# Dividing the probabilities inside the split instead of ahead of it

## The chip, the cores and the metric

The kernel runs on 1 core of a Trainium2 chip. The metric is the device time of one execution in microseconds. Five engines work beside each other, each through its own queue of instructions in order: TensorE (PE, matmuls), VectorE (DVE), ScalarE (ACT), GpSimd (POOL) and SyncE (SP, which issues the transfers). Semaphores written out by hand order the engines among each other.

## The reference, cut to what matters

The computation is one decoder layer over 16 sequences of 128 tokens and 256 features: attention with 16 heads of 128, a long convolution with gates, and a linear layer, each with a layer norm ahead and a residual. The change lies in the attention, in the row softmax:

```python
scores = jnp.einsum('bhqd,bhkd->bhqk', q, k) / jnp.sqrt(jnp.float32(D_HEAD))
probs = jax.nn.softmax(scores, axis=-1)
values = jnp.einsum('bhqk,bhkd->bhkd', probs, v)
```

The last line keeps `k` and sums over `q`: each key's value row is multiplied by the sum of that key's column of probabilities. So the kernel needs the column sums of the divided probabilities.

## The kernel before, in words

The 16 sequences are worked on in 4 groups of 4 sequences (`NB = 4`), and each group goes through 16 heads; head number n = 16 g + h runs from 0 to 63. A tile of 128 x 512 holds one head of the 4 sequences. Each engine has a loop over steps t = 0 to 15 of a group, written out by hand, in which the heads are staggered: in step t TensorE projects Q, K and V of head t, makes the scores of head t-1, the column sums of head t-2 and the output product of head t-3. Negative heads are those of the group before.

TensorE multiplies in a format with fewer mantissa bits (float32r). Where that would lose too much, an operand is split: ScalarE copies it to float32r (the high part), VectorE subtracts that from the original (the low part), and TensorE multiplies with both.

The path of one head's probabilities is: TensorE `scores` (L1175) into `bank_s`; VectorE `row_max` (L758); ScalarE `exps` (L551), four exponentials of 128 columns, one per sequence, which also give the row sums; VectorE `row_inverse` (L763), 128 x 4; VectorE `divide` (L769), which multiplies the whole tile `probs` by the inverse in place; ScalarE `probs_high` (L559), one copy of 512 columns; VectorE `probs_low` (L774), one subtraction of 512 columns; TensorE `column_sums` (L1184 with the high part, L1186 with the low part), which multiply by a matrix of ones; VectorE `weigh` (L782), which multiplies V by them; then ScalarE `vals_high` (L569), VectorE `vals_low` (L786) and TensorE's output product. `probs` is one buffer, so `exps` of the next head waits for `probs_low`. `probs_hi` and `probs_lo` have two buffers each.

In step t ScalarE's queue holds: high part of the values (t-3), save Q (t), `probs_high` (t-2), save K (t), `exps` (t-1), save V (t), and reads of the shared bank `bank_x` in fixed places. VectorE's holds: `weigh` (t-3), `row_inverse` and `divide` (t-2), `vals_low` (t-3), `probs_low` (t-2), `row_max` (t-1), then pieces of the layer norms, the gates and, in the first group, the weight preparation (`prep_low` L864, L868; `binarise` L883). In the first group GpSimd splits the Q and K weights of each head (`split_head`: `w_hi` L434, then `w_lo` L437); in all groups it makes products for the convolution (L461). After the last group comes a tail with its own order, in which the last three heads' column sums and output products are worked off and then the rest of the layer is done for the last group; there VectorE's queue holds `divide` of head 63 directly ahead of the normalisation L741.

Of the kernel before, what the change touches and what calls it, by code (L numbers as in the profile page):

```python
# [23 lines left out]
F32 = mybir.dt.float32  # L24
FR = mybir.dt.float32r
ALU = mybir.AluOpType
ACT = mybir.ActivationFunctionType
# [3 lines left out]
def decoder_layer(nc, x, ctx_in, w_qkv, w_o, ssm, skip, w_lin, bias, out):  # L31
    P = 128
    NSEQ, SEQ, DM = x.shape
    HD = P
    HEADS = w_o.shape[0] // HD
    PAIRS = HEADS // 2
    KC = DM // P
    NB = 4
# [45 lines left out]
    def runs(kind, h):  # L84

        return kind != "first" or h >= 0

    ctx = ExitStack()
    with ctx:
        def sb(name, shape, dt=F32):  # L90
            return ctx.enter_context(nc.sbuf_tensor(name, [P] + shape, dt))
# [4 lines left out]
        def sem(name):  # L96
            return ctx.enter_context(nc.semaphore(name))
# [25 lines left out]
        probs = sb("probs", [NB, SEQ])  # L123
        neg_max = sb("neg_max", [2, NB])
        row_sum = sb("row_sum", [2, NB])
        row_inv = sb("row_inv", [2, NB])
        probs_hi = sb("probs_hi", [2, NB, SEQ], FR)
        probs_lo = sb("probs_lo", [2, NB, SEQ], FR)
# [74 lines left out]
        qk_ready = [sem("q_ready"), sem("k_ready")]  # L203
        scores_done, max_ready, probs_ready = sem("scores_done"), sem("max_ready"), sem("probs_ready")
        inv_ready, col_done = sem("inv_ready"), sem("col_done")
        divided, probs_hi_ready, probs_lo_ready = sem("divided"), sem("probs_hi_ready"), sem("probs_lo_ready")
        v_done, v_saved = sem("v_done"), sem("v_saved")
        vals_ready, vals_hi_ready, vals_lo_ready = sem("vals_ready"), sem("vals_hi_ready"), sem("vals_lo_ready")
        att_done, x2_summed = sem("att_done"), sem("x2_summed")
# [21 lines left out]
        def after(eng, signal, count):  # L231

            if not isinstance(count, int) or count > 0:
                eng.wait_ge(signal, count)
# [295 lines left out]
        def _(act):  # L530
# [23 lines left out]

            def probs_high(g, h):

                act.wait_ge(divided, g * HEADS + h + 1)
                after(act, col_done, g * HEADS + h - 1)
                nc.scalar.activation(probs_hi[:, h % 2], probs[:, :, :], ACT.Copy).then_inc(probs_hi_ready, 1)  # L559

            def save_v(g, h):
                act.wait_ge(v_done, g * HEADS + h + 1)
# [159 lines left out]
        def _(dve):  # L722
# [38 lines left out]
            def row_inverse(g, h):  # L761
                dve.wait_ge(probs_ready, g * HEADS + h + 1)
                nc.vector.reciprocal(row_inv[:, h % 2], row_sum[:, h % 2]).then_inc(inv_ready, 1)  # L763

            def divide(g, h):

                dve.wait_ge(inv_ready, g * HEADS + h + 1)
                inv = row_inv[:, h % 2].rearrange("p (b k) -> p b k", k=1).to_broadcast([P, NB, SEQ])
                nc.vector.tensor_tensor(probs[:, :, :], probs[:, :, :], inv, ALU.mult).then_inc(divided, 1)  # L769

            def probs_low(g, h):

                dve.wait_ge(probs_hi_ready, g * HEADS + h + 1)
                nc.vector.tensor_tensor(probs_lo[:, h % 2], probs[:, :, :], probs_hi[:, h % 2].bitcast(F32),  # L774
                                        ALU.subtract).then_inc(probs_lo_ready, 1)

            def weigh(g, h):

                dve.wait_ge(v_saved, g * HEADS + h + 1)
                dve.wait_ge(col_done, g * HEADS + h + 1)  # L780
                v = v_sb[:, h % VBUF]
                nc.vector.tensor_tensor(v, bank_c[:, :], v, ALU.mult).then_inc(vals_ready, 1)  # L782
# [37 lines left out]
            def sum_x2(p, s, tail=False):  # L820

                if s == 0:
                    dve.wait_ge(x2_loaded, 16 * (p + 1))
                if tail:
                    dve.wait_ge(att_done, END - 3 * (1 - s))
                elif s == 0:
                    dve.wait_ge(att_done, (p + 1) * HEADS)
                t = x2[:, 2 * s:2 * s + 2].rearrange("p b n -> p (b n)")
                nc.vector.tensor_tensor(t, bank_o[s][:, :], t, ALU.add).then_inc(x2_summed, 1)
# [9 lines left out]
            def read_bank(kind, g, at):  # L839

                what, s = USES[kind].get(at, ("", 0))
                if what == "lin_w":
                    dve.wait_ge(x_hi_ready, 1)
                    nc.vector.tensor_tensor(lin_lo[:, :, :].rearrange("p c n -> p (c n)"), bank_x[:, :],
                                            lin_hi[:, :, :].rearrange("p c n -> p (c n)").bitcast(F32),
                                            ALU.subtract).then_inc(x_read, 1)
                if what == "ln3":
                    half = slice(2 * s * P, (2 * s + 2) * P)
                    dve.wait_ge(x_hi_ready, 1 + 2 * (g - 1) + s + 1)
                    nc.vector.tensor_tensor(ln3_lo[:, :, half], bank_x[:, :].rearrange("p (c t) -> p c t", c=KC),  # L850
                                            ln3_hi[:, :, half].bitcast(F32), ALU.subtract).then_inc(x_read, 1)
                if what not in ("back", "lin"):
                    return
                if what == "lin":
                    dve.wait_ge(y_biased, 2 * (g - 1) + s + 1)
                dve.wait_ge(x_written, bank_turn(kind, g, (what, s)))
                t = (y if what == "lin" else x2)[:, 2 * s:2 * s + 2].rearrange("p b n -> p (b n)")
                nc.vector.tensor_tensor(t, bank_x[:, :], t, ALU.add).then_inc(x_read, 1)
# [31 lines left out]
            def group(kind, g, last):  # L890
                for t in range(HEADS):
                    if runs(kind, t - 3):
                        weigh(g, t - 3)
                    if runs(kind, t - 2):
                        row_inverse(g, t - 2)
                        divide(g, t - 2)
                    if kind != "first":
                        if t == 3:
                            sum_x2(g - 1, 0)
                            sum_x2(g - 1, 1)  # L900
                        if t > 0:
                            read_bank(kind, g, (t - 1, 3))
                        for piece in MIX_GAP.get(t, ()):
                            mixing_piece(kind, g, piece)
                        if t == 13:
                            ln_normalise(2, g - 1, x2, 1)
                    read_bank(kind, g, (t, 0))
                    if runs(kind, t - 3):
                        vals_low(g, t - 3)
                    if runs(kind, t - 2):  # L910
                        probs_low(g, t - 2)
                    read_bank(kind, g, (t, 1))
                    if runs(kind, t - 1):
                        row_max(g, t - 1)
                    if t == HEADS - 1 and not last:
                        xT_low(g + 1)
                    read_bank(kind, g, (t, 2))
                    if kind == "first":
                        if t % 2 == 0 and 2 <= t // 2 + 1 < PAIRS:
                            prep_low(t // 2 + 1)  # L920
                        if t in (3, 5):
                            binarise(t // 2 - 1)
                        if t in (13, 14):
                            ln1_moments(g + 1, t - 13)
                    else:
                        if t == 2 and not last:
                            ln1_moments(g + 1, 0)
                            ln1_moments(g + 1, 1)
                        if t == 3:
                            x2_moments(g - 1, 0)  # L930
                            x2_moments(g - 1, 1)
                        if t == 4:
                            ln_normalise(1, g - 1, x2, 0)
                            ln_normalise(1, g - 1, x2, 1)
                        for piece in MIX.get(t, ()):
                            mixing_piece(kind, g, piece)
                        if t == 11:
                            x3_moments(kind, g, 0)
                        if t == 12:
                            x3_moments(kind, g, 1)  # L940
                            ln_normalise(2, g - 1, x2, 0)
                    if t == 14 and not last:
                        if kind != "first":
                            dve.wait_ge(x_written, bank_turn(kind, g, ("ln3", 1)))
                        ln_normalise(0, g + 1, x_in, 0)
                        ln_normalise(0, g + 1, x_in, 1)

            def tail(g):
# [68 lines left out]
                    nc.vector.tensor_tensor(o[:, 6], o[:, 6], o[:, 7], ALU.add).then_inc(tail_pair, 1)  # L1017

                row_inverse(g, -2)
                divide(g, -2)  # L1020
                sum_x2(g - 1, 0, True)
                weigh(g, -3)
                probs_low(g, -2)
# [2 lines left out]
                x2_moments(g - 1, 0)  # L1026
                weigh(g, -2)
                row_inverse(g, -1)
                divide(g, -1)
                ln_normalise(1, g - 1, x2, 0)  # L1030
                probs_low(g, -1)
                vals_low(g, -2)
# [411 lines left out]
```

## Time and profile before

| | us |
|---|---|
| median of 3 runs | 550.8 (550.7 to 550.82) |
| profiled execution | 550.96 |
| its span | 549.2 |
| PE busy | 542.5 |
| DVE busy | 386.6 |
| ACT busy | 331.6 |
| POOL busy | 133.3 |

The span runs from the first to the last instruction of the profiled execution; the time of an execution is about 1.8 us longer. In the tables of the profile L12 is line 12 of the kernel, `out<-in` names what an instruction writes and reads, and `xN` how many there were. Matmuls are pipelined, so one starts before the one ahead has ended.

### The profile page before, as it was taken

The page shows a single profiled execution, that of the slowest core. Times are in us where ns is not written, and L with a number is a line of the kernel's source. Part 1 is how long each engine was busy: PE and PEld are TensorE (multiplying, and loading weights), DVE is VectorE, ACT ScalarE, POOL GpSimd, SP SyncE. Part 2 cuts the span into 40 slices and gives each one's busy share as a digit, 9 for nine tenths or more (in the row PEclk, how much of TensorE's full clock was granted, in tenths as well). Part 3 has the DMA queues.
Part 4 walks back from the last instruction along what each step waited for, and adds up shares of the span by engine and source line. Part 5 has one row for each costly group of instructions (what it writes and reads, how often), then busy time and mean ns, then how long its engine had stood idle before and what let it go on. Part 6 is the DMA issues. An engine that isn't in the chain of part 4 may idle for free.

```text
span 549.2 us, 9828 instructions
## 1 busy us (share of the span) xinstructions
PE 542.5 (99%) x3457; PEld 487.3 (89%) x3457; DVE 386.6 (70%) x722; ACT 331.6 (60%) x972; POOL 133.3 (24%) x199
## 2 busy tenths in 40 slices
PE   8999999999999999999999999999999999999997
PEld 6888888898888888889888888899988889999996
DVE  5688666664767888654486899764457788863787
ACT  3777666666656665556566665655665666555623
POOL 4543385242110003523020002612201000352201
PEclk9999999999999999999999999999999999999999
DMA  7999473213122232116112232123212214225001
GB/s 244 287 341 353 140 217 137 78 38 116 40 78 77 99 95 77 40 39 192 64 53 78 77 116 78 38 78 115 78 40 78 76 39 145 89 78 154 0 2 39
DMA packets 46562, 57.70 MB, mean 105 GB/s; under 512 B 3473, under 2 KB 31537, under 8 KB 46385
## 3 DMA queue, kind: packets, MB, share of 16 engines
q1 hardware_dynamic: 46512, 57.07, 32.0%
q8 instruction: 28, 0.46, 0.4%
q14 instruction: 22, 0.17, 0.1%
HBM read 46.55 MB, written 12.61 MB: 108 GB/s over the span
## 4 chain that ended last, share of the span: by engine, by line
PE 92%; DVE 4%; ACT 2%; issue 1%; DMA 1%; POOL 0%; DVEq 0%; ACTq 0%
PE bank_s L1175 10%; PE bank_q L1089 5%; PE bank_v L1089 5%; PE bank_q L1087 5%; PE bank_o L1087 5%; PE bank_o L1089 5%; PE bank_v L1087 5%; PE bank_q L1088 5%; PE bank_o L1088 5%; PE bank_v L1088 5%; PE bank_k L1087 5%; PE bank_k L1089 5%; PE bank_k L1088 5%; PE bank_x L1253 3%; PE bank_c L1184 3%; PE bank_c L1186 3%
## 5 line engine op out<-in xcount | busy, mean ns | idle before, releaser
L461 POOL TENSOR_TENSOR shared<-ctx_T 128x256 f32<-128x256 f32 (+7 forms) x128 | 67.5, 562 | 230.4 <-DVE ln L813 161.6
L551 ACT ACTIVATE probs<-bank_s,neg_max 128x128 f32<-128x128 f32 x256 | 90.7, 369 | 53.7 <-DVE neg_max L758 53.6
L782 DVE TENSOR_TENSOR v_sb<-bank_c,v_sb 128x512 f32<-128x512 f32 x64 | 44.2, 691 | 61.3 <-PE bank_c L1186 60.1
L774 DVE TENSOR_TENSOR probs_lo<-probs,probs_hi 128x512 fp32r<-128x512 f32 x64 | 50.6, 790 | 35.3 <-ACT probs_hi L559 35.1
L1087 PE MATMUL bank_o<-wo_hi,vals_hi 128*128 128x256 f32 x252 | 71.1, 282 | 0.0
L1089 PE MATMUL bank_o<-wo_hi,vals_lo 128*128 128x256 f32 x252 | 70.6, 280 | 0.0
L1088 PE MATMUL bank_o<-wo_lo,vals_hi 128*128 128x256 f32 x252 | 70.6, 280 | 0.0
L569 ACT ACTIVATE vals_hi<-v_sb 128x512 fp32r<-128x512 f32 x63 | 39.7, 630 | 48.4 <-DVE v_sb L782 48.4
L1175 PEld LDWEIGHTS bank_s<-arena 128*128 128x128 f32 x512 | 65.3, 191 | 3.0
L1175 PE MATMUL bank_s<-arena 128*128 128x128 f32 x512 | 67.4, 274 | 0.0
L758 DVE TENSOR_REDUCE neg_max<-bank_s 128x4 f32<-128x512 f32 x64 | 44.1, 689 | 30.6 <-PE bank_s L1175 29.7
L1087 PE MATMUL bank_v<-xT_hi,wv_hi 128*128 128x512 f32 (+1 forms) x140 | 57.7, 412 | 0.0
L1087 PE MATMUL bank_q<-xT_hi,w_hi 128*128 128x512 f32 (+1 forms) x142 | 55.3, 390 | 0.1
L607 ACT ACTIVATE conv<-bank_x 128x288 f32<-128x288 f32 x58 | 23.9, 412 | 51.5 <-PE bank_x L1255 48.4
L1087 PE MATMUL bank_k<-xT_hi,w_hi 128*128 128x512 f32 (+1 forms) x142 | 54.2, 382 | 0.0
L1089 PE MATMUL bank_q<-xT_hi,w_lo 128*128 128x512 f32 (+1 forms) x142 | 52.9, 372 | 0.0
L551 ACT ACTIVATION_READ_ACCUMULATOR probs<-bank_s,neg_max 128x1 f32 x256 | 52.7, 206 | 0.0
L1088 PE MATMUL bank_q<-xT_lo,w_hi 128*128 128x512 f32 (+1 forms) x142 | 52.7, 371 | 0.0
L1089 PE MATMUL bank_k<-xT_hi,w_lo 128*128 128x512 f32 (+1 forms) x142 | 52.5, 370 | 0.0
L1089 PE MATMUL bank_v<-xT_hi,wv_lo 128*128 128x512 f32 (+1 forms) x140 | 52.5, 375 | 0.0
L1088 PE MATMUL bank_k<-xT_lo,w_hi 128*128 128x512 f32 (+1 forms) x142 | 52.4, 369 | 0.0
L1088 PE MATMUL bank_v<-xT_lo,wv_hi 128*128 128x512 f32 (+1 forms) x140 | 52.1, 372 | 0.0
(214 smaller groups left out, 1271.6 us busy)
## 6 DMA issues: line engine op xcount, KB each, us to landing
w_hi<-split_weights SPq DMA_DIRECT2D x52, 256.0 KB, 2.6
w_lo<-split_weights SPq DMA_DIRECT2D x52, 256.0 KB, 2.9
w_raw<-in_L_attn_w_qkv SPq DMA_DIRECT2D x32, 128.0 KB, 3.5
split_weights<-w_hi SPq DMA_DIRECT2D x16, 256.0 KB, 2.9
split_weights<-w_lo SPq DMA_DIRECT2D x16, 256.0 KB, 4.1
arena<-in_x SPq DMA_DIRECT2D x8, 256.0 KB, 4.2
shared<-in_L_attn_w_qkv SPq DMA_DIRECT2D x8, 256.0 KB, 4.1
shared<-in_L_attn_w_o SPq DMA_DIRECT2D x8, 256.0 KB, 4.8
```

What stands on the lines that cost most here:

```text
L461: last = nc.gpsimd.tensor_tensor(o, k_i, k_j, ALU.mult)
L551: last = nc.scalar.activation(probs[:, b], bank_s[:, b * SEQ:(b + 1) * SEQ], ACT.Exp, bias=neg_max[:, h % 2, b:b + 1], accum_out=row_sum[: ...
L569: nc.scalar.activation(vals_hi[:, :], v_sb[:, h % VBUF], ACT.Copy).then_inc(vals_hi_ready, 1)
L607: nc.scalar.activation(o, i, ACT.Copy).then_inc(x_read, 1)
L758: nc.vector.tensor_reduce(out=neg_max[:, h % 2], in_=bank_s[:, :].rearrange("p (b k) -> p b k", b=NB), op=ALU.max, axis=AX.X, negate=True) ...
L774: nc.vector.tensor_tensor(probs_lo[:, h % 2], probs[:, :, :], probs_hi[:, h % 2].bitcast(F32), ALU.subtract).then_inc(probs_lo_ready, 1)
L782: nc.vector.tensor_tensor(v, bank_c[:, :], v, ALU.mult).then_inc(vals_ready, 1)
L1087: nc.tensor.matmul(out_, a_hi, b_hi, start=start, stop=False)
L1088: nc.tensor.matmul(out_, a_hi, b_lo, start=False, stop=False)
L1089: return nc.tensor.matmul(out_, a_lo, b_hi, start=False, stop=stop)
L1175: last = nc.tensor.matmul(bank_s[:, s], qk[:, 0, r, s], qk[:, 1, r, s], start=True, stop=True)
L1184: nc.tensor.matmul(bank_c[:, :], ones, probs_hi[:, h % 2].rearrange("p b k -> p (b k)"), start=True, stop=False)
```

## The change

The division is no longer an instruction of its own. ScalarE's copy to the high part becomes four copies, one per sequence, each scaled by that sequence's column of `row_inv`. VectorE's subtraction becomes four instructions, one per sequence, each of which multiplies `probs` by the inverse and subtracts the high part. Each waits for its own copy; only the last signals. `probs` keeps the undivided exponentials. The semaphore `divided` goes; `probs_hi_ready` now counts 4 per head.

```diff
             def probs_high(g, h):
 
-                act.wait_ge(divided, g * HEADS + h + 1)
+                act.wait_ge(inv_ready, g * HEADS + h + 1)
                 after(act, col_done, g * HEADS + h - 1)
-                nc.scalar.activation(probs_hi[:, h % 2], probs[:, :, :], ACT.Copy).then_inc(probs_hi_ready, 1)
+                for b in range(NB):
+                    nc.scalar.activation(probs_hi[:, h % 2, b], probs[:, b], ACT.Copy,
+                                         scale=row_inv[:, h % 2, b:b + 1]).then_inc(probs_hi_ready, 1)
...
-            def divide(g, h):
-
-                dve.wait_ge(inv_ready, g * HEADS + h + 1)
-                inv = row_inv[:, h % 2].rearrange("p (b k) -> p b k", k=1).to_broadcast([P, NB, SEQ])
-                nc.vector.tensor_tensor(probs[:, :, :], probs[:, :, :], inv, ALU.mult).then_inc(divided, 1)
-
             def probs_low(g, h):
 
-                dve.wait_ge(probs_hi_ready, g * HEADS + h + 1)
-                nc.vector.tensor_tensor(probs_lo[:, h % 2], probs[:, :, :], probs_hi[:, h % 2].bitcast(F32),
-                                        ALU.subtract).then_inc(probs_lo_ready, 1)
+                for b in range(NB):
+                    dve.wait_ge(probs_hi_ready, NB * (g * HEADS + h) + b + 1)
+                    last = nc.vector.scalar_tensor_tensor(probs_lo[:, h % 2, b], probs[:, b], row_inv[:, h % 2, b:b + 1],
+                                                          probs_hi[:, h % 2, b].bitcast(F32), ALU.mult, ALU.subtract)
+                last.then_inc(probs_lo_ready, 1)
```

The three calls of `divide` (one in VectorE's group loop, two in its tail) are removed.

## Rows read from the trace of the kernel before

**Rows 1.** The page's first part: busy time and instructions of each engine.
```profile
PE 542.5 (99%) x3457; PEld 487.3 (89%) x3457; DVE 386.6 (70%) x722; ACT 331.6 (60%) x972; POOL 133.3 (24%) x199
```
**Rows 2.** Waits of TensorE's weight loads: total us, times, longest us.
```profile
PEld bank_x L1253 <- DVE ln_lo L850: 1.2, 3, 0.5
PEld bank_c L1184 <- DVE probs_lo L774: 0.7, 2, 0.5
```
**Rows 3.** Groups of instructions, VectorE and ScalarE: busy us, mean ns, idle before.
```profile
L774 DVE TENSOR_TENSOR probs_lo<-probs,probs_hi 128x512 fp32r<-128x512 f32 x64 | 50.6, 790 | 35.3 <-ACT probs_hi L559 35.1
L769 DVE TENSOR_TENSOR probs<-probs,row_inv 128x512 f32<-128x512 f32 x64 | 46.2, 722 | 2.2
...
L559 ACT ACTIVATE probs_hi<-probs 128x512 fp32r<-128x512 f32 x64 | 40.0, 626 | 0.7 <-DVE probs L769 0.7
```
**Rows 4.** Groups of ScalarE without and with one per-partition operand.
```profile
L684 ACT ACTIVATE ln<-x,minus_mean 128x256 f32<-128x256 f32 x2 | 1.0, 502 | 0.0
...
L679 ACT ACTIVATE ln<-x 128x256 f32<-128x256 f32 x2 | 0.8, 412 | 3.0 <-DVE x L953 3.0
```
**Rows 5.** Timeline of head 0's split: start us, us, instruction.
```profile
21.97 0.66 ACT L559 ACTIVATE probs_hi<-probs 128x512 fp32r<-128x512 f32 x1
22.49 0.63 ACT L543 ACTIVATE arena<-bank_k 128x512 f32<-128x512 f32 x1
...
22.09 1.04 POOL L434 TENSOR_TENSOR w_hi<-w_raw,zero 128x512 fp32r<-128x512 f32 x1 [2.79 <-DMA split_weights<-w_lo]
23.21 1.61 POOL L437 TENSOR_TENSOR w_lo<-w_raw,w_hi 128x512 fp32r<-128x512 f32 x1
...
22.66 1.02 DVE L774 TENSOR_TENSOR probs_lo<-probs,probs_hi 128x512 fp32r<-128x512 f32 x1 [1.63 <-ACT probs_hi L559]
...
23.73 0.49 PE L1184 MATMUL bank_c<-probs_hi,one_r 128*128 128x512 f32 x1
```
**Rows 6.** Timeline: two short VectorE instructions beside a weight split of GpSimd.
```profile
42.54 0.72 DVE L883 TENSOR_SCALAR shared<-shared,alpha 128x256 f32<-128x256 f32 x1
43.18 1.46 DVE L883 TENSOR_SCALAR shared<-shared,alpha 128x256 f32<-128x256 f32 x1
...
43.19 1.29 POOL L437 TENSOR_TENSOR w_lo<-w_raw,w_hi 128x512 fp32r<-128x512 f32 x1
```
**Rows 7.** Timeline of head 1.
```profile
28.27 1.16 DVE L774 TENSOR_TENSOR probs_lo<-probs,probs_hi 128x512 fp32r<-128x512 f32 x1 [0.29 <-ACT probs_hi L559]
30.73 0.40 PE L1184 MATMUL bank_c<-probs_hi,one_r 128*128 128x512 f32 x1
```
**Rows 8.** Timeline of head 25, beside the convolution's products.
```profile
209.72 0.93 POOL L461 TENSOR_TENSOR shared<-ctx_T 128x256 f32<-128x256 f32 x1 [53.84 <-DVE ln L813]
210.09 1.11 DVE L774 TENSOR_TENSOR probs_lo<-probs,probs_hi 128x512 fp32r<-128x512 f32 x1
212.89 0.40 PE L1184 MATMUL bank_c<-probs_hi,one_r 128*128 128x512 f32 x1
```
**Rows 9.** Timeline of the tail, heads 62 and 63.
```profile
514.75 0.68 DVE L774 TENSOR_TENSOR probs_lo<-probs,probs_hi 128x512 fp32r<-128x512 f32 x1
515.49 0.49 PE L1184 MATMUL bank_c<-probs_hi,one_r 128*128 128x512 f32 x1
...
518.57 0.69 DVE L769 TENSOR_TENSOR probs<-probs,row_inv 128x512 f32<-128x512 f32 x1
519.18 0.41 DVE L741 TENSOR_SCALAR ln<-x,mv,rstd 128x256 f32<-128x256 f32 x1
519.96 0.69 DVE L774 TENSOR_TENSOR probs_lo<-probs,probs_hi 128x512 fp32r<-128x512 f32 x1
520.06 0.41 PE L1102 MATMUL bank_s<-ident,ln 128*128 128x128 f32 x2 [0.21 <-DVE ln L741]
```
**Rows 10.** Timeline of the tail: a product of 128 columns and the next.
```profile
529.06 0.28 DVE L271 TENSOR_TENSOR shared<-conv,ln_T 128x128 f32<-128x128 f32 x1
529.26 0.55 DVE L273 TENSOR_TENSOR shared<-conv,ln_T 128x384 f32<-128x384 f32 x1
```

More of the change, by code:

```diff
@@ L205, in decoder_layer @@
         inv_ready, col_done = sem("inv_ready"), sem("col_done")
-        divided, probs_hi_ready, probs_lo_ready = sem("divided"), sem("probs_hi_ready"), sem("probs_lo_ready")
+        probs_hi_ready, probs_lo_ready = sem("probs_hi_ready"), sem("probs_lo_ready")
         v_done, v_saved = sem("v_done"), sem("v_saved")
@@ L895, in group @@
                         row_inverse(g, t - 2)
-                        divide(g, t - 2)
                     if kind != "first":
@@ L1019, in tail @@
                 row_inverse(g, -2)
-                divide(g, -2)
                 sum_x2(g - 1, 0, True)
@@ L1028, in tail @@
                 row_inverse(g, -1)
-                divide(g, -1)
                 ln_normalise(1, g - 1, x2, 0)
```

## The prediction

> **What bounds the kernel now.** I read the busy times first. TensorE is busy 99% of the span, VectorE 70%, ScalarE 60%, GpSimd 24% [rows 1]. So a change that touches only VectorE and ScalarE moves the time only where TensorE waits for one of them, or where it makes TensorE wait. The list of waits says how much that is: the column sums L1184, which take both parts of the probabilities, waited for `probs_lo` in 2 of 64 heads, 0.7 us in all [rows 2]. The divided probabilities appear in no wait of TensorE by any other way. Then I went through the timeline head by head and set the end of `probs_lo` against the start of the column sums that read it. It is 0.05 us in head 0 (22.66 + 1.02 = 23.68, sums at 23.73 [rows 5]), 0.06 us in head 62 (514.75 + 0.68, sums at 515.49 [rows 9]), 1.30 us in head 1 [rows 7], 1.69 us in head 25 [rows 8]. Heads 2 and 57 have about as much as head 25, head 63 about half a microsecond; each of the other 57 has over 2 us. So three places count: the start (heads 0 to 2), the middle as long as no head loses more than 1.7 us, and the tail.
>
> **What is removed.** 64 divisions of 722 ns, and 64 plain subtractions of 790 ns [rows 3]. The row inverse stays.
>
> **What is added on ScalarE.** One copy of 512 columns (626 ns [rows 3]) becomes four of 128 with a scale read from memory. The price of such a copy is in no row. A 256-wide activation with constant scale took 412 ns, one with one operand per partition 502 ns [rows 4]: one such operand costs about 90 ns. From 626 and 412 a column costs 0.84 ns, so 128 columns without it take 305 ns and with it 395 ns. If nothing overlaps, four take 1.58 us; but a copy starts before the one ahead has ended (21.97 + 0.66 = 22.63, the next started at 22.49 [rows 5]: 0.14 us), and with 0.1 us of overlap four take 3 x 0.295 + 0.395 = 1.28 us. I take 1.28, 0.65 us more than now. Over 64 heads that is 42 us on an engine that has 40% of the span free, and inside a step it ends before ScalarE's next wait for TensorE or VectorE, or moves work that has over a microsecond in hand. In itself: 0 in the loop.
>
> **What is added on VectorE.** Four scaled subtractions of 128 columns. There is no row of that form. The nearest is a product of 128 columns, 0.28 us long and followed 0.20 us later by the next [rows 10]; a 512-wide operation is followed after 0.61 us (519.18 after 518.57 [rows 9]). So four take 3 x 0.20 + 0.28 = 0.88 us where one took 0.69, the engine is held 0.20 us longer, and the division saves 0.61. As a bound from above I take 0.27 us apiece if the per-partition operand costs as much as on ScalarE per instruction, 1.1 us in all. Per head VectorE gets 0.4 us back. It comes back as idle time, since it waits for others in nearly every step.
>
> **The start is where I expect the price.** In head 0, `probs_hi` starts at 21.97 because ScalarE is working through its queue, not because of the division (0.7 us long, and in 64 heads ScalarE waited only 0.7 us for it [rows 3]); so nothing is gained. The four pieces would be ready at 22.37, 22.66, 22.96 and 23.25. Now GpSimd: it splits the next weights, `w_hi` from 22.09 to 23.13 and `w_lo` from 23.21 [rows 5]. The one wide `probs_lo` took 1.02 us instead of 0.69, that is, it did nothing until about 22.99, the end of `w_hi`; and `w_lo` took 1.61 us instead of the 1.29 it has elsewhere [rows 6], that is, it did nothing until VectorE was through. The two engines take turns by whole instructions. In head 1 `probs_lo` took 1.16 us in the same way [rows 7]. What happens to several short ones is shown by L883, two VectorE instructions of 256 columns beside the same pair on GpSimd: the first took 0.72 us (it waited out `w_hi`), the second was issued at 43.18, `w_lo` at 43.19, and the second then took 1.46 us while `w_lo` ran at its full pace of 1.29 [rows 6]. Short pieces let GpSimd in between. (L883 reads one tensor and a per-partition operand, the new form two tensors and one; that two tensors wait too is what head 0 shows.) So in head 0 the first piece runs at 22.99 to 23.2, `w_lo` comes in at 23.21 and holds until about 24.4, and the rest follow. Whatever the order, by the time the fourth piece can start (not before 23.28) GpSimd has asked; the sum is 22.99 + 4 x 0.20 + 1.2 of `w_lo` + 0.08 = 25.07, and the column sums start at 25.1 instead of 23.73. TensorE stands 1.37 us longer, and as all of its later work is in order behind it and 99% busy, nothing gives this back. With pieces of 0.27 it is 1.65.
>
> The Trainium skill has a rule for this (SBUF — State Buffer, "Who interferes with whom"): a VectorE instruction with two inputs in SBUF and a GpSimd instruction that reads SBUF exclude each other for their whole length, and the order of issue decides who blocks. The rows above agree on the blocking (0.72 and 1.46 against 1.29); on the order they show that a start 0.01 us ahead in the records does not win. Were it a slowing in proportion instead, as 1.02 to 0.69 alone could be read, the four pieces would take 4 x 0.20 x 1.5 = 1.2 us from 22.4 on and the column sums would start at 23.7: no loss at all.
>
> Heads 1 and 2 meet the same pair of GpSimd. There TensorE comes 1.37 us later and so does GpSimd's `w_hi`, which waits for TensorE; VectorE's queue (maximum, weight preparation, weighting) follows head 0's last piece. Against its start as now, head 1's `probs_lo` would end 0.8 + 1.2 - 0.68 = 1.3 us later, and up to 0.3 later or earlier as VectorE's queue comes to it, against 1.30 us in hand [rows 7]; head 2 has half a microsecond more in hand and the same to lose. I take 0.1 us of new waiting for both, with 0 and 0.6 as bounds.
>
> **The middle.** GpSimd's products are short there. In head 25 the wide `probs_lo` took 1.11 us behind one of them (209.72, 0.93 [rows 8]); four pieces, each behind a product of about 0.5 us, would take 4 x (0.2 + 0.5) = 2.8 us from about 209.6 on (the first quarter is ready then), so until 212.4, against column sums at 212.89. That fits: 0, with 0.5 us times three such heads if I am 0.6 off.
>
> **The tail.** GpSimd is idle. VectorE is the chain here. `probs_lo` of head 62 ends 0.20 later, so TensorE's column sums too (515.49). The division of head 63 (518.57 to 519.18) goes, so the normalisation starts at 518.57 + 0.20 = 518.77 instead of 519.18, and TensorE, which waited 0.21 us for it at 520.06 [rows 9], is now late by its own 0.20 instead. That is a gain between 0 and 0.2. ScalarE's four pieces of head 63 start at 519.22 and end at 520.50, VectorE's last at 520.8, while the old end was 519.96 + 0.69 = 520.65 with half a microsecond in hand: covered. I take -0.1 us, bounds -0.2 and +0.3.
>
> **Sum.** 1.37 + 0.1 + 0 - 0.1 = +1.4 us. The profiled execution took 550.96 us for a span of 549.2 (1.76 around it, which the change does not touch); it would be 552.4. The median of the runs shown is 550.8, 0.16 below the profiled one; so 552.2.
>
> **Rivals.**
> - The pieces get through ahead of GpSimd, or the new form doesn't share its way with GpSimd. Then head 0 ends with the last quarter: 23.28 + 0.28 = 23.56, sums at 23.6, -0.13, with the tail -0.2, so 550.6: no change that can be told. For it: there is no row of this form, and its pace beside GpSimd is unmeasured. Against it: L883 has the very phase of head 0, 0.01 us ahead of `w_lo`, and lost. It decides whether column sums 0 start before or after 24.
> - Part of it: `w_lo` gets in but costs less, or the tail gives back more. 0.3 to 1.1 us, about 551.5.
> - More of it: also heads 1 to 4 of the first group, and heads 25, 41 and 57, run out of slack, since `probs_lo` in pieces delays the row maximum and with it the next exponentials, and the lag adds up from head to head. 3 x 0.5 in the middle plus 0.6 in the start: 552.2 + 2.1 = 554.3.
> - Faster: TensorE's three waits for `ln_lo` (0.4 us each, 1.2 us in all [rows 2]) go with the freed VectorE time. Those end on ScalarE's `ln_hi`, which the change leaves where it is; 550.8 - 1.2 = 549.6 is the most.
> - ScalarE's quarters are as dear as 0.6 us each (then 2.4 us in head 0): 21.97 + 2.4 + 0.3 = 24.7, sums 0 at 24.7 even without GpSimd, +1.0, and +0.6 in the tail: 552.4, hardly to be told apart from my forecast by the time alone, but by the duration of the copies.
>
> **How the numbers follow.** 0.2%, 1.1 us, is about what a measurement can tell from no change. The forecast with its near variants (1.1 to 2.2 us more) has 0.47, the dear copies 0.03, the accumulated lag 0.08: slower 0.58. Pieces unhindered 0.23 and the partial case 0.14: same 0.37. Faster 0.05. The range runs from 550.4 (unhindered pieces and the tail's gain) to 553.2 (head 0 at 0.27 us apiece, heads 1 and 2 at their bound); left out are the accumulated lag's far part and the faster case.
>
> **What would show it.** Right: column sums of head 0 near 25.1, ahead of them a VectorE piece over 1.2 us long beside a `w_lo` of 1.29; every later matmul shifted by the same amount up to the tail. Wrong: `w_lo` still 1.6 us long and the pieces short; a column sum in the middle with TensorE idle before it; a quarter copy far from 395 ns or a quarter subtraction far from 280; the normalisation in the tail not 0.4 us earlier relative to head 62's weighting.

## The result: 4 us slower, and the profile after

The changed kernel takes 554.78 us (median of 4 runs, 554.57 to 555.1) against 550.81 (4 runs, 550.7 to 551.35): 3.97 us or 0.7% slower, ratio 1.007 with a 95% interval of 1.0057 to 1.0084. The forecast was 552.2 with a range of 550.4 to 553.2. The sign was right, the size was not: 1.4 us forecast, 4.0 measured, outside the range. The profiled execution took 554.77 us with a span of 553.0.

From the page of the changed kernel and its tables: busy time by engine; two groups (busy us, mean ns, idle before); the wait of TensorE's weight loads (us, times, longest).

```profile
PE 544.0 (98%) x3457; PEld 487.7 (88%) x3457; DVE 388.2 (70%) x850; ACT 363.3 (66%) x1164; POOL 124.5 (23%) x199
...
L771 DVE SCALAR_TENSOR_TENSOR probs_lo<-probs,row_inv,probs_hi 128x128 fp32r<-128x128 f32 x256 | 98.4, 434 | 31.6 <-ACT probs_hi L560 30.9
...
L560 ACT ACTIVATE probs_hi<-probs,row_inv 128x128 fp32r<-128x128 f32 x256 | 81.4, 397 | 0.0
...
PEld bank_c L1179 <- DVE probs_lo L771: 4.6, 7, 1.3
```

Against [rows 1] VectorE, meant to be relieved of 64 divisions, is busy 1.6 us more: the division and the wide subtraction were 46.2 + 50.6 us [rows 3], the quarters alone are 98.4. The wait of the column sums for `probs_lo` was 0.7 us in 2 heads [rows 2] and is now 4.6 us in 7.

Where it goes is seen by setting the start of each head's column sums before and after side by side. The step is what the head adds.

| head | before | after | later by | step |
|---|---|---|---|---|
| 0 | 23.73 | 24.25 | 0.52 | +0.52 |
| 1 | 30.73 | 31.54 | 0.81 | +0.29 |
| 2 | 37.62 | 38.84 | 1.22 | +0.41 |
| 5 | 59.26 | 60.56 | 1.30 | +0.08 (heads 3 to 5) |
| 6 | 66.64 | 68.22 | 1.58 | +0.28 |
| 7 | 73.55 | 75.69 | 2.14 | +0.56 |
| 8 | 80.44 | 83.92 | 3.48 | +1.34 |
| 10 | 94.98 | 98.71 | 3.73 | +0.25 (heads 9, 10) |
| 61 | 513.28 | 517.08 | 3.80 | +0.07 (heads 11 to 61) |
| 62 | 515.49 | 519.74 | 4.25 | +0.45 |
| 63 | 521.17 | 525.00 | 3.83 | -0.42 |

In these profiles 3.73 us of it come in the first eleven heads, beside which GpSimd splits the weights (in the changed kernel its last split ends at 105.4 us); the next 51 heads add 0.07 us, and the last two 0.03 together. Head 0's step is a net one: TensorE reached it 0.19 us earlier in the profile after (the V projection of that step starts at 21.83, before at 22.01), so head 0 itself costs 0.7. Head 8 costs most; its timeline after (start us, us, instruction), the four quarters, GpSimd beside them, and the column sums:

```profile
80.79 1.38 DVE L771 SCALAR_TENSOR_TENSOR probs_lo<-probs,row_inv,probs_hi 128x128 fp32r<-128x128 f32 x1
82.09 0.70 DVE L771 SCALAR_TENSOR_TENSOR probs_lo<-probs,row_inv,probs_hi 128x128 fp32r<-128x128 f32 x1
82.71 0.64 DVE L771 SCALAR_TENSOR_TENSOR probs_lo<-probs,row_inv,probs_hi 128x128 fp32r<-128x128 f32 x1
83.28 0.59 DVE L771 SCALAR_TENSOR_TENSOR probs_lo<-probs,row_inv,probs_hi 128x128 fp32r<-128x128 f32 x1
...
80.40 1.62 POOL L437 TENSOR_TENSOR w_lo<-w_raw,w_hi 128x512 fp32r<-128x512 f32 x1
81.98 0.66 POOL L461 TENSOR_TENSOR shared<-ctx_T 128x256 f32<-128x256 f32 x1
82.60 0.60 POOL L461 TENSOR_TENSOR shared<-ctx_T 128x224 f32<-128x224 f32 x1
83.17 0.55 POOL L461 TENSOR_TENSOR shared<-ctx_T 128x192 f32<-128x192 f32 x1
...
83.92 0.50 PE L1179 MATMUL bank_c<-probs_hi,one_r 128*128 128x512 f32 x1 [1.05 <-DVE probs_lo L771]
```

Each quarter waits out one GpSimd instruction: the first the weight split, the other three one product each. The four take 83.87 - 80.79 = 3.08 us. Undisturbed they take 1.2, as in head 12 (1.23 us from 110.07). The prediction had this behaviour from [rows 5, 6], and it is the same in kind.

### The profile page after: what moved, and what is told of

It is laid out like the page before. It is cut to its first block, busy times and chain, and to the rows that moved or that the text cites. A ratio compares the mean times of both kernels' runs of the same rounds, so it can differ in the third digit from the quotient of the medians.

```text
span 553.0 us, 10148 instructions
## 1 busy us (share of the span) xinstructions
PE 544.0 (98%) x3457; PEld 487.7 (88%) x3457; DVE 388.2 (70%) x850; ACT 363.3 (66%) x1164; POOL 124.5 (23%) x199
## 4 chain that ended last, share of the span: by engine, by line
PE 82%; DVE 10%; ACT 5%; issue 2%; DMA 0%; POOL 0%; ACTq 0%; DVEq 0%
PE bank_s L1170 9%; PE bank_o L1082 5%; PE bank_o L1084 5%; PE bank_o L1083 5%; PE bank_q L1082 5%; PE bank_q L1084 5%; PE bank_v L1084 5%; PE bank_v L1082 5%; PE bank_q L1083 5%; PE bank_v L1083 4%; PE bank_k L1082 4%; PE bank_k L1084 4%; PE bank_k L1083 4%; DVE probs_lo L771 4%; PE bank_x L1248 3%; PE bank_x L1249 3%
## 5 line engine op out<-in xcount | busy, mean ns | idle before, releaser
L771 DVE SCALAR_TENSOR_TENSOR probs_lo<-probs,row_inv,probs_hi 128x128 fp32r<-128x128 f32 x256 | 98.4, 434 | 31.6 <-ACT probs_hi L560 30.9
L461 POOL TENSOR_TENSOR shared<-ctx_T 128x256 f32<-128x256 f32 (+7 forms) x128 | 60.9, 510 | 231.3 <-DVE ln L811 159.4
L560 ACT ACTIVATE probs_hi<-probs,row_inv 128x128 fp32r<-128x128 f32 x256 | 81.4, 397 | 0.0
L784 DVE TENSOR_TENSOR vals_lo<-v_sb,vals_hi 128x512 fp32r<-128x512 f32 x63 | 48.8, 775 | 34.6 <-ACT vals_hi L571 34.2
```

Source lines behind the costliest of these rows:

```text
L461: last = nc.gpsimd.tensor_tensor(o, k_i, k_j, ALU.mult)
L560: nc.scalar.activation(probs_hi[:, h % 2, b], probs[:, b], ACT.Copy, scale=row_inv[:, h % 2, b:b + 1]).then_inc(probs_hi_ready, 1)
L771: last = nc.vector.scalar_tensor_tensor(probs_lo[:, h % 2, b], probs[:, b], row_inv[:, h % 2, b:b + 1], probs_hi[:, h % 2, b].bitcast(F32) ...
L784: nc.vector.tensor_tensor(vals_lo[:, :], v_sb[:, h % VBUF], vals_hi[:, :].bitcast(F32), ALU.subtract).then_inc(vals_lo_ready, 1)
```

## The experiments

Times are medians; the number in brackets is that of the kernel before, run on the same chip. A is the theory that VectorE's short instructions take turns with GpSimd's; B, the rival, that ScalarE's 0.65 us per head adds up. "Step" is again the growth of the column sums' lateness against the profiled kernel before.

**1. ScalarE's part alone.**
```diff
-                nc.scalar.activation(probs_hi[:, h % 2], probs[:, :, :], ACT.Copy).then_inc(probs_hi_ready, 1)
+                for b in range(NB):
+                    last = nc.scalar.activation(probs_hi[:, h % 2, b], probs[:, b], ACT.Copy, scale=one[:, 0:1])
+                last.then_inc(probs_hi_ready, 1)
```


> ScalarE's part alone: the kernel before, with the copy of the divided probabilities made in four quarters whose scale is a per-partition operand holding 1.0; VectorE still divides and subtracts in one wide instruction each. Theory A (the loss comes from VectorE's short instructions taking turns with GpSimd): ScalarE is 0.65 us later per head, which the slack of 1.3 us and more covers in all heads but 0: 551.0 to 551.6, column sums of head 0 waiting 0.6 us longer and no other head's. Theory B (the loss is ScalarE's 0.65 us, added up from head to head in the first group through maximum, exponentials and copies): about 553 or more, with new waits in heads 1, 2 and 6 to 8 as in the changed kernel.

Measured 551.92 (550.84), ratio 1.0018, 1.0008 to 1.0027: +1.1 us. In the profiled execution head 0 adds 0.78, head 63 adds 0.18, and heads 1 to 13 add 0.01 together. So there is no building up: B falls. The time is 0.3 us over what A expected; head 0 is dearer than said, and head 63, of which A said nothing, adds to it. The cost at head 0 is in part this run's own: its one wide subtraction has to wait for the last of the four copies, while in the changed kernel each quarter waits for its own copy only.

**2. VectorE's part alone.**
```diff
-                nc.vector.tensor_tensor(probs_lo[:, h % 2], probs[:, :, :], probs_hi[:, h % 2].bitcast(F32),
-                                        ALU.subtract).then_inc(probs_lo_ready, 1)
+                for b in range(NB):
+                    last = nc.vector.scalar_tensor_tensor(probs_lo[:, h % 2, b], probs[:, b], one[:, 0:1],
+                                                          probs_hi[:, h % 2, b].bitcast(F32), ALU.mult, ALU.subtract)
+                last.then_inc(probs_lo_ready, 1)
```


> VectorE's part alone: the kernel before with its division and its one wide copy on ScalarE, but the subtraction in four scaled quarters (scale 1.0 from memory). Theory A: a good part of the loss stands, 552.5 to 555, with single quarters over 1 us long beside GpSimd's weight splits in the first group. Theory B: the quarters only take 0.5 us more VectorE time; 551.0 to 551.8 (head 0 and the tail).

Measured 555.4 (550.84), ratio 1.0078, 1.0063 to 1.0094: +4.6 us, more than the whole change. Head 63, where the division still stands ahead of the normalisation, gives nothing back here, and head 0 steps by 1.01. Its steps repeat those of the changed kernel: heads 6, 7 and 8 add 0.28, 0.57 and 1.35. The cause lies in the quarters of VectorE. The time is above the range that A gave (552.5 to 555): it was wrong by 0.4 us.

**3 and 4. GpSimd reads nothing.** Both kernels with the weight split replaced by fills; the weights of Q and K are then constants, so the rest of the computation runs on other data.
```diff
-                nc.gpsimd.tensor_tensor(hi, raw, zero[:, :].to_broadcast([P, 2 * KC * HD]),
-                                        ALU.add).then_inc(w_hi_ready, 1)
+                nc.gpsimd.memset(hi.bitcast(F32), 0.015625).then_inc(w_hi_ready, 1)
...
-                nc.gpsimd.tensor_tensor(lo, raw, hi.bitcast(F32), ALU.subtract).then_inc(w_ready, 1)
+                nc.gpsimd.memset(lo.bitcast(F32), 0.0).then_inc(w_ready, 1)
```


> The changed kernel with GpSimd's two weight-split instructions per head in the first group replaced by fills with a constant, which read nothing; the weights of Q and K are then constants. To be set against the next run, which does the same to the kernel before. Theory A: the quarters are not held up, the difference of the two is 0.5 us or less. Theory B: the difference stays at 2 us or more, since ScalarE's and VectorE's own longer instructions are all there.

> The kernel before with the same fills in place of GpSimd's weight splits. Both theories: 550.5 to 551, since nearly nothing of TensorE's time waits on the splits; head 0's wait of 0.25 us goes, as its subtraction takes 0.69 us instead of 1.02.

Measured: the changed kernel so altered 550.62, the kernel before so altered 550.70, beside 550.84 for the kernel before. The 4 us are gone: the two medians differ by less than 0.1 us. ScalarE's and VectorE's quarters are all still there (VectorE's have a mean of 370 ns now, median 352, the longest 645). A fill is also shorter, 0.53 us against 1.2 and 1.4 us for the two instructions that it replaces, so by the time alone one could say that the fills merely left more room. The trace says more: the quarters run beside the fills and are not held up at all. In each of heads 0 to 12 the four take 1.22 or 1.23 us, the undisturbed time. Head 7 of the altered changed kernel:

```profile
69.27 1.23 DVE L770 SCALAR_TENSOR_TENSOR probs_lo<-probs,row_inv,probs_hi 128x128 fp32r<-128x128 f32 x4 [0.16 <-ACT probs_hi L559]
...
69.74 0.53 POOL L434 MEMSET w_hi<- 128x512 f32 x1 [5.82 <-PE bank_k L1083]
70.33 0.53 POOL L436 MEMSET w_lo<- 128x512 f32 x1
```

The convolution's products were left in, and heads 6 to 8 add nothing: it takes the weight splits to make them late. With GpSimd's pair so short, the products also start earlier, so this pair of runs doesn't say what the products alone would do to quarters that are late already. In the altered changed kernel one wait of the column sums for `probs_lo` is left, that of head 62. The view is the waits of TensorE's weight loads:

```profile
PEld bank_c L1178 <- DVE probs_lo L770: 0.6, 1, 0.6
```

**5. The changed form from group 1 on.** Heads 0 to 15 keep the division, the wide copy and the wide subtraction.
```diff
+    def new_form(n):
+        return n >= HEADS
```
(`divide`, `probs_high` and `probs_low` ask it for head n and take the one form or the other.)

> The changed form only in groups 1 to 3 and the tail; the 16 heads of the first group keep the division, the wide copy and the wide subtraction. The theory that all of the loss comes from the first group, where GpSimd splits the weights: 550.6 to 551.0, no new wait of TensorE before the tail, head 62 +0.45 us and head 63 back to 0. The rival, that the changed form costs in every group a little: the loss that is left is 3/4 of 4 us in proportion to the heads, 553 or more.

Measured 550.71 (550.72), ratio 1.0, 0.9991 to 1.0009. So all of the loss is from the first group, and 48 heads of the changed form cost nothing that can be measured (the interval is 0.5 us to either side). This run also shows what one profile can't tell of head 0. Its first group is that of the kernel before, and yet its profiled execution (551.59 us, against a median of 550.71) has 0.58 us more at head 0. From its timeline:

```profile
22.64 1.62 DVE L799 TENSOR_TENSOR probs_lo<-probs,probs_hi 128x512 fp32r<-128x512 f32 x1 [1.63 <-ACT probs_hi L574]
...
21.31 1.04 POOL L441 TENSOR_TENSOR w_hi<-w_raw,zero 128x512 fp32r<-128x512 f32 x1 [2.02 <-PE bank_k L1114]
22.43 1.28 POOL L444 TENSOR_TENSOR w_lo<-w_raw,w_hi 128x512 fp32r<-128x512 f32 x1
```

GpSimd's pair began 0.8 us earlier than in [rows 5], because a transfer had landed earlier, and the wide `probs_lo` met `w_lo` instead of the end of `w_hi`. Head 0 is worth 0.6 us more or less from one execution to the next; its step in the table above, and in experiment 1, has that uncertainty.

**6. The changed form in head 63 alone** (`return n == GROUPS * HEADS - 1`).

> The kernel before with the changed form in the last head (63) alone. In the changed kernel the tail lost 0.45 us at head 62 (four quarters) and won 0.42 us at head 63 (no division ahead of the normalisation). If these are two separate effects, the gain alone is left: 550.8 - 0.4 = 550.4 (550.3 to 550.6). The rival, that the 0.42 was only the old wait run off because TensorE came later: 550.8.

Measured 550.29 (550.72; 11 and 33 runs), ratio 0.999, 0.9981 to 0.9999: 0.4 us faster, as expected, by an interval that just leaves 1 out; among ten such comparisons that alone would be thin evidence, and the trace carries the claim. In its trace the normalisation starts at 518.70 (519.18 [rows 9]) and TensorE's transposes at 519.73 without a wait (520.06 [rows 9]):

```profile
518.70 0.73 DVE L756 TENSOR_SCALAR ln<-x,mv,rstd 128x256 f32<-128x256 f32 x2
519.48 1.23 DVE L794 SCALAR_TENSOR_TENSOR probs_lo<-probs,row_inv,probs_hi 128x128 fp32r<-128x128 f32 x4
...
519.73 0.60 PE L1127 MATMUL bank_s<-ident,ln 128*128 128x128 f32 x4
```

Head 63 steps by -0.39, and this is the one version that beats both kernels.

**7. Weight preparation later, in the kernel before.**
```diff
                         probs_high(g, t - 2)
+                    if kind == "first" and t % 2 == 0 and t > 0 and t // 2 + 1 < PAIRS:
+                        prep_high(t // 2 + 1)
...
-                    if kind == "first" and t % 2 == 1 and t // 2 + 2 < PAIRS:
-                        prep_high(t // 2 + 2)
```


> The kernel before with ScalarE's two weight-preparation copies of the first group moved from the end of odd steps to behind the copy of the probabilities in the even steps. Head 0's high part then starts 1 us earlier, its subtraction is through before GpSimd's split begins, and TensorE's wait of 0.25 us goes: 550.5 to 550.6. If another wait ends last at head 0, nothing changes: 550.8.

Measured 550.61 (550.72), ratio 0.9994, 0.9986 to 1.0003: not told from no change. In the profiled execution the column sums of head 0 start at 23.39 right behind the matmul ahead, so the wait is gone there, but head 0 moves by itself (experiment 5), and the time does not confirm the gain.

**8. Experiments 6 and 7 together.**

> Both of the two edits before: the changed form in head 63 alone and the weight preparation later. If both hold they add: 550.1 to 550.3; if neither does, 550.8.

Measured 550.38 (550.72), ratio 0.9992, 0.9983 to 1.0001: no better than experiment 6 alone. The two don't add as expected.

**9. Four plain quarters on VectorE.**
```diff
+                for b in range(NB):
+                    last = nc.vector.tensor_tensor(probs_lo[:, h % 2, b], probs[:, b], probs_hi[:, h % 2, b].bitcast(F32),
+                                                   ALU.subtract)
+                last.then_inc(probs_lo_ready, 1)
```


> The kernel before with the subtraction in four plain quarters of 128 columns (no scale): against the four scaled quarters (e2, 555.4) this tells what the per-partition operand and the two-step form cost. A plain product of 128 columns took 0.28 us, a scaled quarter 0.35. If the number of turns lost to GpSimd is what counts: 554 to 555.4, still several waits of TensorE in the first group. If the length of the quarters counts: under 552.5.

Measured 553.45 (550.67), ratio 1.005, 1.0034 to 1.0067: +2.8 us, between the two expectations. The same number of pieces, each 0.07 us shorter, costs 1.8 us less than in experiment 2. So the number of pieces alone doesn't set the time. Heads 6 and 7, which added 0.85 us there, add nothing here, while head 8 adds 1.31, as before. Whether the shorter quarters do this by their length, passed on from head to head, or by meeting GpSimd at another moment, this run doesn't separate. That the moment counts for the single quarter is seen in head 7 (71.42 to 74.28):

```profile
71.42 0.73 DVE L775 TENSOR_TENSOR probs_lo<-probs,probs_hi 128x128 fp32r<-128x128 f32 x1 [0.31 <-ACT probs_hi L559]
72.08 0.28 DVE L775 TENSOR_TENSOR probs_lo<-probs,probs_hi 128x128 fp32r<-128x128 f32 x1
72.28 1.38 DVE L775 TENSOR_TENSOR probs_lo<-probs,probs_hi 128x128 fp32r<-128x128 f32 x1
73.58 0.70 DVE L775 TENSOR_TENSOR probs_lo<-probs,probs_hi 128x128 fp32r<-128x128 f32 x1
...
70.92 1.09 POOL L434 TENSOR_TENSOR w_hi<-w_raw,zero 128x512 fp32r<-128x512 f32 x1 [4.24 <-PE bank_k L1091]
72.08 1.42 POOL L437 TENSOR_TENSOR w_lo<-w_raw,w_hi 128x512 fp32r<-128x512 f32 x1
```

The second quarter, 0.28 us long, is the only one that waited for nothing: it was handed its turn at the end of `w_hi`, and `w_lo` had to wait. The next two lost theirs, one to `w_lo` and one to a product of the convolution.

**10. Two plain halves** (as experiment 9, `for b in (0, 2)`, slices of two sequences).

> The same with two plain halves of 256 columns. At most one turn is lost more than with one wide instruction: one weight-split instruction of GpSimd, 1.0 to 1.3 us. If the number of turns counts, head 0 loses up to 1.2 us, the others have slack: 551 to 552. If being in pieces at all is what costs, near 554.

Measured 552.41 (550.67), ratio 1.0033, 1.002 to 1.0046: +1.7 us, 0.4 us over the expectation, with steps of 0.37 at head 0 and 0.40, 0.28 and 0.10 at heads 8 to 10. From one instruction over two to four the time goes 550.7, 552.4, 553.5.

**11. Weight preparation later, in the changed kernel** (the edit of experiment 7).

> The changed kernel with ScalarE's two weight-preparation copies of the first group moved behind the quarter copies. In heads 6 to 8 the lateness of the low part is passed on from head to head (low part, maximum, exponentials, ScalarE's queue, quarter copies, low part), and in every second step the two preparation copies, 1.05 us, lie on that way. If the lag is carried by this ring, heads 6 to 8 lose well under 2 us and the time is 552 to 553.5. If each head's loss is its own alone, 554.5 or so.

Measured 552.63 (550.67), ratio 1.0035, 1.0022 to 1.0049: +2.0 us where the changed kernel had +4.0, so 2.0 us come back. In its profiled execution heads 6 to 8 step by 0.95 in place of 2.18, which is 1.2 us of it. Another 1.0 us comes back ahead of them: heads 0 to 5 step by 0.28 in place of 1.30, head 0 by 0.24 of that, which is within its own scatter. The quarters are held up as before (head 7 is 3.6 us long in the trace, 70.51 to 74.14), so it is not the turns that became fewer, but what lies on the way from one head's low part to the next.

## Why the prediction was wrong in size

**What bounds the kernel: right.** One reading is off: the prediction counts head 41 among those with over 2 us in hand, and it had 1.69. Nothing came of it. Where TensorE had over 2 us in hand outside the first group, nothing moved: 0.07 us over 51 heads.

**The price of the copies: right.** Forecast 395 ns, measured 397 mean and 392 median; the group of copies is busy 41.4 us more (81.4 against 40.0), forecast 42, and ScalarE as a whole 31.7 us more, as records that overlap count once there. That it costs nothing in the loop holds too (experiment 1). At head 0 and head 63 it costs when one wide subtraction has to wait for all four copies, 1.1 us in experiment 1's time; in the changed kernel each quarter waits for its own.

**The price of the subtractions: wrong.** 0.28 us and a distance of 0.20 were taken from [rows 10], a form without a per-partition operand; the scaled quarter takes 0.35 and follows after 0.26 to 0.29. The plain quarter does take 0.28 (experiment 9). The difference, 1.2 us undisturbed for four where 0.88 stood, eats most of the 0.4 us per head that VectorE was to get back. The upper bound of 1.1 us was too low, and experiments 2 and 9 show 1.8 us between the two forms.

**Head 0: mechanism right, place wrong.** 25.1 was forecast, 24.25 came: 0.52 us later than before where 1.37 had been said. That this term was too dear by 0.85 us hid part of what the other heads cost. In this execution GpSimd's pair began at 22.86, not at 22.09, and three quarters got through ahead of it, the fourth waited:

```profile
22.22 0.35 DVE L771 SCALAR_TENSOR_TENSOR probs_lo<-probs,row_inv,probs_hi 128x128 fp32r<-128x128 f32 x1 [2.12 <-ACT probs_hi L560]
...
23.09 1.11 DVE L771 SCALAR_TENSOR_TENSOR probs_lo<-probs,row_inv,probs_hi 128x128 fp32r<-128x128 f32 x1
...
22.86 1.19 POOL L434 TENSOR_TENSOR w_hi<-w_raw,zero 128x512 fp32r<-128x512 f32 x1 [3.76 <-DMA split_weights<-w_lo]
```

The working took the start of a transfer-released instruction from one execution as fixed. Experiment 5 shows it is not.

**Heads 1 and 2 at 0.1 together, heads 3 to 10 at nothing: this is the step that failed.** The sum compared each head's slack with one head's loss, 1.3 us against a slack of 2 to 3 us, as if each started from the old schedule. It doesn't: heads 1 and 2 added 0.70 us together and heads 3 to 10 added 2.51, so 3.2 us stand where the sum has 0.1. The late low part delays the row maximum, that the next exponentials, those ScalarE's queue and the next quarter copies, and these the next low part. In the changed kernel the low part of head 7 ends at 75.63 and that of head 8 at 83.87: 8.24 us for a step in which TensorE needs 6.89. The pieces of the ring are in the trace (ScalarE, start us, us):

```profile
76.26 0.37 ACT L551 ACTIVATE probs<-bank_s,neg_max 128x128 f32<-128x128 f32 x1 [2.83 <-DVE neg_max L760]
...
77.65 0.61 ACT L566 ACTIVATE v_sb<-bank_v 128x512 f32<-128x512 f32 x1
78.13 0.65 ACT L576 ACTIVATE wv_hi<-shared 128x512 fp32r<-128x512 f32 x1
78.65 0.65 ACT L578 ACTIVATE wo_hi<-shared 128x512 fp32r<-128x512 f32 x1
79.17 0.65 ACT L571 ACTIVATE vals_hi<-v_sb 128x512 fp32r<-128x512 f32 x1
79.69 0.61 ACT L543 ACTIVATE arena<-bank_q 128x512 f32<-128x512 f32 x1
80.16 1.29 ACT L560 ACTIVATE probs_hi<-probs,row_inv 128x128 fp32r<-128x128 f32 x4
```

From 75.63 the row maximum takes until 76.26, the exponentials until 77.65, the queue until 80.16, and the quarters with their turns until 83.87. The turns are 1.9 us of it (3.08 against 1.2 undisturbed); without them the ring would be about 6.4 us, under TensorE's 6.89. Even from head 6 to head 7, without the two preparation copies (L576, L578) in the queue, it was 7.47 (68.16 to 75.63). Once late, the quarters also fall on GpSimd's pair in each of these heads, since that pair waits for the K projection of the same step; in the kernel before, the wide subtraction of heads 3 and 5 to 8 took 0.69 us and was held up by nothing. Experiment 11 takes 1.05 us out of this ring in every second step and gets 2.0 us back, 1.2 of them in heads 6 to 8; experiments 3 and 4 take the turns out, and everything goes. So it takes both, the turns and the ring. Experiment 1 shows that the ring with ScalarE's longer copies alone stays under TensorE's step. The prediction named this as a rival, "the lag adds up from head to head", with the right mechanism and the right group, and 0.08 of the chances. That its 554.3 lies near the 554.8 is luck: it put the losses at heads 1 to 4 (0.6 us) and in the middle (1.5 us), and they came at heads 1 and 2 and 6 to 10, with none in the middle. What spoke against setting it aside was in the trace of the kernel before: heads 1 and 2 had only 1.3 and 1.8 us in hand, and with their own loss of 1.3 they could give back nothing.

**The middle: right, at less than the forecast.** Head 25's four quarters, each behind a product, took from 213.35 to 215.45, 2.1 us where 2.8 had been said, and the column sums came at 216.61, as they would have anyway.

**The tail: right in net.** Head 62 cost 0.45 (forecast 0.20, the dearer quarters), head 63 gave 0.42 back (forecast 0.3), net +0.03 where -0.1 was said. What was missed is that the two can be had apart (experiment 6).

The rule of the Trainium skill that the prediction weighed (SBUF — State Buffer, "Who interferes with whom") describes what was found: of two such instructions the second to issue is blocked for the whole length of the first. Head 8 above agrees, 1.38 us for a quarter of 0.35.

## What to carry to other kernels

Cutting a VectorE instruction that reads two SBUF tensors into n pieces gives GpSimd n chances to go first, so beside a busy GpSimd count one GpSimd instruction per piece, not only the pieces' own fixed cost. Slack that is read head by head can't be compared with a loss per head when a ring of engines passes the lateness on: add up the ring (here 8.24 us) and set it against the bound engine's step (6.89). And an engine that is 30% idle is no reason to relieve it; the one place where dropping the division paid was where it stood directly ahead of what TensorE waited for.

## What the runs showed of the hardware that had not been expected

The scaled subtraction with a per-partition operand (`SCALAR_TENSOR_TENSOR`, 128 columns) takes 0.35 us where the plain one takes 0.28. Two starts in the same 0.01 us don't tell who goes first: a quarter issued at 73.00 together with `w_lo` (73.00, 1.29) in head 7 of the changed kernel took 1.44 us, while at 72.08 in experiment 9 the quarter won and `w_lo` took 1.42. Fills on GpSimd, which read nothing, held up no quarter beside them: 1.22 to 1.23 us for four in heads 0 to 12 (experiment 3). That the order within such a tie follows some rule of its own remains open.
